# Order of the scaling of y, order of the late loads, and slots of the W1 preparation in a GNN layer with top-2 experts

## The chip, the cores and the metric

One core of one Trainium2 chip. The metric is the device time of one execution in microseconds; the time before is the median of three runs. Five engines have an instruction stream each: TensorE (PE; its weight loads are PEld), VectorE (DVE), ScalarE (ACT), GpSimd (POOL) and SyncE (SP); they wait for each other through semaphores only. SPq and ACTq are DMA issues and register instructions of SyncE and ScalarE.

## The reference

```python
agg = jax.ops.segment_sum(x[src], dst, num_segments=2500)     # of the layernormed x, 80000 edges
h = jax.nn.relu((x + agg) @ W1 + b1)
out = h @ W2 + b2
x = x + out                                                   # x2 below
xt = _layernorm(x)
gate = softmax(xt @ Wg); topv, topi = top_k(gate, 2); topv /= sum(topv) + 1e-6
for e in range(8):                                            # H = 256, D = 512
    h = gelu(xt @ W1[e] + b1[e], approximate=False)
    ye = h @ W2[e] + b2[e]
    out = out + ye * scores[:, e:e + 1]
x = x + out
```

2500 nodes of 512 columns; the experts are computed only for the tokens that chose them.

## The kernel before, in words

All orders are written out by hand; there is no scheduler. Each engine has one program, and semaphores (`S["..."]`) tie them.

*First layer* (to about 120 us): layernorm and first GNN matmul of 20 tiles of 125 nodes.

*Graph stage* (about 120 to 403 us): the adjacency is built as counts in 125 windows of 20 nodes. VectorE makes one-hots for a window (`one_hots`, L1118, up to four windows ahead), TensorE multiplies them (`window`, L1493), ScalarE copies the counts out of PSUM (`take_counts`, L706). Five groups of 25 windows make rounds `it` = 0 to 4, and while round `it` builds its counts, TensorE sums the neighbours of group `it` - 1 (`sums_tile`, L1509) and does the second GNN layer of group `it` - 2 in four parts q (`mlp2`, L1548). The loop over `j` = 0..24 counts the windows of a round. TensorE needs the counts of window w - 2 taken before it starts window w.

*Preparation of the experts' W1*, in the same loop, on fixed `j` (`up_slot`, positions `UP_AT`): each expert's W1 (512 KB) is loaded (`load_up`), its absolute values are summed over the inputs by TensorE (`up_sizes` on ScalarE, `up_sums` on TensorE into bank SM, which `mlp2` uses too), VectorE turns the sums into powers of two and multiplies (`up_scales`, L1165 to L1169), ScalarE rounds to fp16 (`up_high`, L759), VectorE subtracts (`up_low`, L1175), and both parts are stored to DRAM as `up_d` (`store_up`). The inverse scale of each of the 256 hidden columns is stored too (`inverse_d`), to be read back as a column per expert (`up_undo`).

*Routing* (403 to 448 us): top-2, slots, and the tables of tokens in 47 blocks of 128 (44 of them real with these inputs, 3 empty at the end). Meanwhile SyncE stores x2 and its normalised form and loads weights for experts 0 to 5 (`load_expert`: `up_d` and W2, 512 KB each; `AHEAD` = 6). When all stores have landed (`x2_landed`) it issues `eb1_col`, `up_undo`, eight broadcasts of b2 (`b2_all`, 256 KB each) and the weights of experts 6 and 7.

*Block loop* (467 to 642 us), for block k: TensorE does the first expert layer (L1653: 24 matmuls, hidden half m = 0 and then m = 1), turns the tokens of block k + 1 (`turn`, L1630), then does the second layer (L1663: six matmuls), each half of it after VectorE has split gelu's result. ScalarE: `gelu` of both halves (L890), `turned_high` (L864, `xT_hi` for block k + 1), `take_block` (a wait for a gather), the load of the next expert's number into a register (L895), and `scale_rows(k - 1)` (L881): y of the block before times its score. VectorE: `he_hi` (L1347, a cast) and `he_lo` (L1348) per half, `turned_low` (L1328), `split_low` in blocks 2 to 7, then y = PSUM + b2 (L1357). GpSimd scatters y with an add to DRAM (`add_rows`, L645) once it is scaled and SyncE has let it (`rows_free`), and gathers a later block (`gather`, L639). Y has `YB` = 6 buffers.

## Time and profile before

| | us |
|---|---|
| median of three runs | 652.07 |
| the runs | 650.85, 652.07, 655.24 |
| the profiled execution: time | 655.24 |
| the profiled execution: span, first to last instruction | 653.2 |
| busy in the span: PE, PEld | 557.1, 419.4 |
| busy in the span: DVE, ACT, POOL | 465.6, 282.2, 284.5 |
| mean granted TensorE clock | 0.943 |

The profiled execution is one of the three runs, the longest, and 2.0 us of it lie outside its span. Times are counted from the span's start. Busy shares are averages over stages with different limits, so the rows further down are taken stage by stage.

### The profile page before, as it was taken

To read this page: it belongs to the slowest core of one execution; us is meant where nothing else is said; L and a number is where in the kernel's file an instruction comes from. 1 tells how busy PE (TensorE), PEld (TensorE's weight loads), DVE (VectorE), ACT (ScalarE), POOL (GpSimd) and SP (SyncE) were. 2 spreads that over 40 slices of the span, in tenths; PEclk is the share of its full clock that TensorE was granted. 3 is DMA by queue.
4 is the path that set the end of the run, shared out by engine and by line. 5 is a ranking of instruction groups with operands and counts; after the bars stand their busy time and mean duration, and the time that the engine had idled before them with its cause. 6 is when DMAs were issued, how large, how long until landed. Compare 5 with 4: busy or idle time off the path is not lost.

```text
span 653.2 us, 13261 instructions
## 1 busy us (share of the span) xinstructions
PE 557.1 (85%) x4500; PEld 419.4 (64%) x4501; DVE 465.6 (71%) x962; ACT 282.2 (43%) x539; POOL 284.5 (44%) x230
## 2 busy tenths in 40 slices
PE   5788989999899999999999999613399999999970
PEld 3687979666566667766766565613377777777750
DVE  4777978883699999898895531894187666666662
ACT  3464767332433352335323203450255554555552
POOL 4362332130073563346323523215055686868663
PEclk9899899998999999999999999957599999999995
DMA  8253300200223323432222134578445696979776
GB/s 247 90 140 107 87 1 1 76 1 1 64 66 112 111 83 112 127 103 76 95 81 81 48 95 139 214 256 229 158 71 97 124 164 127 162 139 165 147 114 80
DMA packets 40387, 71.70 MB, mean 110 GB/s; under 512 B 12113, under 2 KB 16353, under 8 KB 39794
## 3 DMA queue, kind: packets, MB, share of 16 engines
q0 software_dynamic: 11136, 25.55, 21.6%
q1 hardware_dynamic: 22359, 31.08, 15.4%
q10 hardware_dynamic: 6834, 14.34, 6.9%
q8 instruction: 32, 0.52, 0.3%
q14 instruction: 26, 0.21, 0.1%
HBM read 43.46 MB, written 29.06 MB: 111 GB/s over the span
## 4 chain that ended last, share of the span: by engine, by line
PE 59%; DVE 18%; ACT 6%; DMA 5%; issue 4%; SPq 4%; POOL 1%; ACTq 1%; POOLq 0%; DVEq 0%; PEldq 0%
PE psum L1509 22%; PE psum L1663 12%; PE psum L1493 7%; PE psum L1548 6%; PE psum L1423 5%; PE psum L1653 5%; DVE hot_lo L1118 3%; ACT he L890 3%; DVE hot_key L1118 3%; DMA w_raw<-in_L_ffn_W 2%; DVE he_lo L1348 2%; DVE he_hi L1347 2%; DMA src_i<-in_src 2%; DVE stat L931 1%; PE psum L1401 1%
## 5 line engine op out<-in xcount | busy, mean ns | idle before, releaser
L1118 DVE TENSOR_TENSOR hot_key<-iota_key,key_w 128x1200 f16<-128x1200 f16 x125 | 107.4, 860 | 28.2 <-PE psum L1493 27.2
L706 ACT ACTIVATE counts<-psum 128x400 bf16<-128x400 f32 x125 | 62.1, 507 | 139.7 <-PE psum L1493 138.3
L645 POOL DMA_INDIRECT out_x<-y,target_i x47 | 76.4, 1625 | 65.4 <-ACT y L881 28.6
L1509 PE MATMUL psum<-counts,z_hi 125*128 125x500 bf16 x400 | 102.2, 377 | 2.3 <-ACT h L733 1.7
L1509 PE MATMUL psum<-counts,z_lo 125*128 125x500 bf16 x400 | 101.6, 377 | 0.0
L1493 PE MATMUL psum<-hot_key,hot_lo 128*128 128x200 f16 x750 | 82.8, 250 | 4.3 <-DVE hot_lo L1118 2.2
L1118 DVE TENSOR_TENSOR hot_lo<-iota_lo,lo_w 128x768 f16<-128x768 f16 x125 | 85.4, 683 | 0.0
L1493 PEld LDWEIGHTS psum<-hot_key,hot_lo 128*128 128x128 f16 x750 | 66.2, 98 | 24.8 <-issue 4.0
L890 ACT ACTIVATE he<-psum,eb_col,up_undo 128x128 f32<-128x128 f32 x94 | 42.4, 457 | 73.1 <-PE psum L1653 70.8
L611 POOL TENSOR_TENSOR xt<-xt_whole,xt 125x512 f16<-125x512 f32 x20 | 50.7, 2537 | 49.8 <-DVE xt L1158 38.8
L615 POOL TENSOR_TENSOR x_res<-x_res,b_row 125x512 f32<-125x512 f32 x20 | 31.5, 1580 | 86.6 <-DMA x_res<-in_x 86.6
L1509 PEld LDWEIGHTS psum<-counts,z_lo 125*128 125x128 f16 x400 | 39.3, 98 | 45.7 <-issue 1.1
L1653 PE MATMUL psum<-xT_hi,w_both 128*128 128x128 f16 x704 | 65.6, 223 | 1.1 <-issue 0.7
L1663 PE MATMUL psum<-w_hi,he_hi 128*128 128x512 f32 x88 | 40.6, 461 | 26.0 <-DVE he_lo L1348 22.1
L1653 PE MATMUL psum<-xT_lo,w_both 128*128 128x128 f16 x352 | 62.5, 222 | 0.0
L1653 PEld LDWEIGHTS psum<-xT_hi,w_both 128*128 128x128 f16 x704 | 53.4, 99 | 14.2 <-DVE xT_lo L1328 10.9
L639 POOL DMA_INDIRECT xg<-xt_d,token_i x47 | 48.0, 1022 | 26.0 <-SPq L486 11.9
L1509 PEld LDWEIGHTS psum<-counts,z_hi 125*128 125x128 f16 x400 | 37.9, 98 | 30.8 <-SPq L470 2.0
L1347 DVE CAST he_hi<-he 128x128 fp32r<-128x128 f32 x94 | 25.5, 272 | 42.5 <-ACT he L890 38.8
L1357 DVE TENSOR_TENSOR y<-psum,b_all 128x512 f32<-128x512 f32 x47 | 32.4, 690 | 28.4 <-PE psum L1663 28.4
L577 POOL TENSOR_TENSOR z_lo<-z,z_hi 125x512 f16<-125x512 f32 x20 | 26.7, 1342 | 51.3 <-ACT z L699 51.3
L1663 PEld LDWEIGHTS psum<-w_hi,he_hi 128*128 128x128 f32 x88 | 16.7, 190 | 40.1 <-DVE he_lo L1348 36.6
(265 smaller groups left out, 1135.4 us busy)
## 6 DMA issues: line engine op xcount, KB each, us to landing
x_res<-in_x SPq DMA_DIRECT2D x20, 224.0 KB
out_x<-x SPq DMA_DIRECT2D x20, 224.0 KB
xt_d<-xt SPq DMA_DIRECT2D x20, 224.0 KB
up_raw<-in_L_ffn_W ACTq DMA_DIRECT2D x8, 512.0 KB, 4.1
up_d<-up_split ACTq DMA_DIRECT2D x8, 512.0 KB
w_both<-up_d SPq DMA_DIRECT2D x8, 512.0 KB, 7.5
w_raw<-in_L_ffn_W SPq DMA_DIRECT2D x8, 512.0 KB, 9.0
W_raw<-in_L_gnn_W ACTq DMA_DIRECT2D x2, 1024.0 KB, 6.0
```

Source lines behind the costliest of these rows:

```text
L611: pool.tensor_tensor(xt[:, q, 1], xt_whole[:, n % 2], xt[:, q, 0], ALU.subtract).then_inc(S["xt_ready"], 1)
L639: pool.indirect_dma_start(out=xg[:, k % XB].rearrange("p a d -> p (a d)"), out_offset=None, in_=xt_d[:, :], in_offset=bass.IndirectOffsetO ...
L645: pool.indirect_dma_start(out=out[:, :], in_=y[:, k % YB], in_offset=None, out_offset=bass.IndirectOffsetOnAxis(ap=target_i[:, k:k + 1], a ...
L706: act.activation(counts[:, it % 2, :, place:place + W], psum[:, WIN + w % 2, 0:MW].rearrange("p (w h) -> p h w", w=W), ACT.Copy).then_inc( ...
L890: act.activation(he[:, m], psum[:, 2 + m, 0:B], ACT.Gelu, bias=eb1_col[:, at], scale=up_undo[:, at]).then_inc(S["gelu_ready"], 1)
L1118: ins = dve.tensor_tensor(hot[:, w % RING].rearrange("p s (n two) -> p s n two", two=2), iota[:].rearrange("p (o n two) -> p o n two", o=1 ...
L1347: step(dve.tensor_copy(he_hi[:, m], he[:, m]))
L1493: ins = mm(psum[:, WIN + w % 2, a * MH:(a + 1) * MH], hot_lo[:, w % RING, k], hot_key[:, w % RING, k], start=(k == 0), stop=(k == SL - 1))
L1509: ins = mm(psum[:, AGG + c, 0:GN], half[:, t, c * 128:(c + 1) * 128], counts[0:P, g % 2, t], start=(t == 0 and n == 0), stop=(t == T - 1 a ...
L1548: ins = mm(psum[0:P, bank + b, 0:columns.stop - columns.start], h_[:, k, rows], w_[:, k, columns], start=(k == 0 and n == 0), stop=(k == K ...
L1653: ins = mm(psum[:, 2 + m, 0:B], w1_both[e][:, half, c, cols], x_[:, c], start=(c == 0 and i == 0), stop=(c == KC - 1 and i == 2))
L1663: ins = mm(psum[:, 4], h_[:, m], w_[e][:, m], start=(m == 0 and n == 0), stop=(m == HC - 1 and n == 2))
```

## The change

Four things.

1. In the block loop ScalarE scales y of block k at the end of block k, and waits for it there; before, it scaled y of block k - 1 after the gelus of block k. The load of the expert's number moves from ahead of the scaling to behind it.
2. SyncE issues the weights of experts 6 and 7 first, then `eb1_col`, then the b2 broadcasts. One semaphore (`eb_in`) counts these; ScalarE and VectorE wait for all of it ahead of their block loops, where VectorE waited for b2 before its first y.
3. The W1 preparation uses slots 7, 12, 17 and 22 of rounds 2 and 3, in place of 2, 12 and 20 of rounds 2 to 4. Store of the expert before and load of the next stand in one place (`next_up`). The first load is issued at the start of round 2.
4. Inverse scales are no longer stored and read back: TensorE turns the row into two columns (`up_sums`), and VectorE reads them from PSUM into `up_undo` (`up_scales`). Semaphores of the routing are split and counted anew.

```diff
-UP_AT = (2, 12, 20)
...
         def up_slot(it, j, late=0):
             turn, left = divmod(WG * (it - 2) + j - late, WG)
-            if it < 2 or left not in UP_AT or turn < 0:
-                return None
-            n = len(UP_AT) * turn + UP_AT.index(left)
-            return n if n <= NE else None
+            n = 4 * turn + (left - 7) // 5
+            return n if it >= 2 and left >= 7 and (left - 7) % 5 == 0 and 0 <= n <= NE else None
...
             sp.sem_inc(S["x2_landed"], 1)
-            sp.dma_start(eb1_col[:], eb1.rearrange("e (k p) -> p (e k)", p=128), allow_slow_non_contiguous=True).then_inc(S["eb_in"], 16)
-            sp.dma_start(up_undo[:], inverse_d.rearrange("e (k p) -> p (e k)", p=128), allow_slow_non_contiguous=True).then_inc(S["eb_in"], 16)
-            for e in range(NE):
-                sp.dma_start(b2_all[:, e], eb2[e:e + 1, :].broadcast_to([128, D])).then_inc(S["b2_in"], 16)
             for e in range(AHEAD, NE):
                 load_expert(e)
+            sp.dma_start(eb1_col[:], eb1.rearrange("e (k p) -> p (e k)", p=128), allow_slow_non_contiguous=True).then_inc(S["eb_in"], 16)
+            for e in range(NE):
+                sp.dma_start(b2_all[:, e], eb2[e:e + 1, :].broadcast_to([128, D])).then_inc(S["eb_in"], 16)
...
-            def store_up(e):
-                act.wait_ge(S["up_scaled"], 2 * e + 2)
-                act.dma_start(up_d[e], up_split[:]).then_inc(S["up_out"], 16)
-                act.dma_start(inverse_d[e:e + 1], up_inverse[0:1]).then_inc(S["up_out"], 16)
+            def next_up(e):
+                if e >= 1:
+                    act.wait_ge(S["up_scaled"], 2 * e)
+                    act.dma_start(up_d[e - 1], up_split[:]).then_inc(S["up_out"], 16)
+                if e + 1 < NE:
+                    load_up(e + 1)
...
-            act.wait_ge(S["undo_ready"], 1)
+            act.wait_ge(S["eb_in"], 16 * (NE + 1))
...
             for k in range(NB):
+                expert = act.value_load(expert_i[0:1, k:k + 1], min_val=0, max_val=NE - 1)
                 for m in range(HC):
...
-                if k + 1 < NB:
-                    expert = act.value_load(expert_i[0:1, k + 1:k + 2], min_val=0, max_val=NE - 1)
-                if k >= 1:
-                    scale_rows(k - 1)
-            scale_rows(NB - 1)
+                act.wait_ge(S["y_taken"], k + 2)
+                act.activation(y[:, k % YB], y[:, k % YB], ACT.Copy, scale=slot_score[:, k:k + 1]).then_inc(S["y_scaled"], 1)
...
             def up_scales(n):
                 dve.wait_ge(S["up_summed"], n + 1)
+                if n < NE:
+                    dve.tensor_scalar(up_inverse[:], psum[:, SM, 0:H], LEAST, None, ALU.max).then_inc(S["up_read"], 1)
                 if n >= 1:
-                    dve.wait_ge(S["up_out"], 32 * n)
...
+                    dve.tensor_scalar(up_undo[:, HC * (n - 1):HC * n].bitcast(I32), psum[:, SM, H:H + HC].bitcast(I32),
+                                      -1, (254 - UP) << 23, ALU.mult, ALU.add).then_inc(S["up_read"], 1)
...
             def up_sums(n, taken):
                 pe.wait_ge(S["x2_ready"], taken)
+                if n >= 1:
+                    pe.wait_ge(S["up_scaled"], 2 * n - 1)
+                    for m in range(HC):
+                        ins = mm(psum[:, SM, H + m:H + m + 1], up_inverse[0:1, m * 128:(m + 1) * 128], ones[0:1], start=True, stop=True)
```

Three places show the new order. In the rows, brackets name the semaphores that an instruction waits for, and line numbers are those of each kernel's own file (L895 and L871 are the load of the expert's number, L881 and L882 the scaling, L890 and L877 the gelu).

ScalarE in the middle of the block loop, before:

```order
L864 ACTIVATE xT_hi<-psum 128x512 [waits turned]
L895 TENSOR_LOAD expert_i [waits xg_in_e]
L895 ISA x2
L881 ACTIVATE y<-y,slot_score 128x512 [waits y_taken]
L890 ISA [waits he_ready,up_done]
L890 ACTIVATE he<-psum,eb_col,up_undo 128x128
```

and now:

```order
L855 ACTIVATE xT_hi<-psum 128x512 [waits turned]
L882 ACTIVATE y<-y,slot_score 128x512 [waits xg_in_e,y_taken]
L871 TENSOR_LOAD expert_i
L871 ISA x2
L877 ISA [waits he_ready,up_done]
L877 ACTIVATE he<-psum,eb_col,up_undo 128x128
```

The scaling stands between xT_hi and the next gelu in both, but before it is that of the block before, whose y is long there, and now it is that of the same block; the load has moved behind it.

SyncE behind the last stores of x2, before:

```order
L487 DMA eb_col<-in_L_ffn_b 128x16x1 [waits x2_out_d,spare_out,x2_out_c,x2_out_a,x2_out_b]
L488 DMA up_undo<-inverse_d 128x16x1
L490 DMA b_all<-in_L_ffn_b 128x512 x8
L438 DMA w_both<-up_d 128x2048
L439 DMA w_raw<-in_L_ffn_W 128x2x512
```

and now:

```order
L434 DMA w_both<-up_d 128x2048 [waits x2_out_d,spare_out,x2_out_c,x2_out_a,x2_out_b]
L435 DMA w_raw<-in_L_ffn_W 128x2x512
L434 DMA w_both<-up_d 128x2048
L435 DMA w_raw<-in_L_ffn_W 128x2x512
L485 DMA eb_col<-in_L_ffn_b 128x16x1
L487 DMA b_all<-in_L_ffn_b 128x512 x8
```

The four weight loads stand first, and the load of up_undo is gone.

VectorE in one expert's up_scales (up_raw is the expert's W1, up_inverse its scales, up_undo the columns; hot_key and hot_lo are one window's one-hots), before:

```order
L1118 TENSOR_TENSOR hot_key<-iota_key,key_w 128x1200 [waits win_done]
L1118 TENSOR_TENSOR hot_lo<-iota_lo,lo_w 128x768
L1165 TENSOR_SCALAR up_inverse<-psum 128x256 [waits up_out,up_summed]
L1167 TENSOR_SCALAR up_inverse<-up_inverse 128x256 [waits up_read]
L1169 TENSOR_TENSOR up_raw<-up_raw,up_inverse 128x1024 [waits dve_step]
```

and now:

```order
L1102 TENSOR_TENSOR hot_key<-iota_key,key_w 128x1200 [waits win_done]
L1102 TENSOR_TENSOR hot_lo<-iota_lo,lo_w 128x768
L1148 TENSOR_SCALAR up_inverse<-psum 128x256 [waits up_summed]
L1150 TENSOR_SCALAR up_undo<-psum 128x2
L1154 TENSOR_SCALAR up_inverse<-up_inverse 128x256 [waits up_read]
L1156 TENSOR_TENSOR up_raw<-up_raw,up_inverse 128x1024 [waits dve_step]
```

One small read of PSUM has come in, and the wait for the store is gone.

## Rows read from the trace of the kernel before

**Rows 1.** Windows of the graph stage: stretch; length, busy of PE, PEld, DVE, ACT, POOL, PEclk, DMA, GB/s

```profile
240.00:300.00 60.00, 58.39 (x407) 40.01 (x405) 54.88 (x102) 21.72 (x40) 25.66 (x12) 1.00 0.31 97
300.00:357.00 57.00, 56.10 (x385) 37.28 (x383) 48.59 (x90) 18.27 (x36) 23.80 (x11) 1.00 0.28 92
```

**Rows 2.** Chain of waits through one block (start us, us, what)

```profile
541.24 1.65 PE psum L1663 x6
542.90 0.70 PE psum L1653 x12
...
543.74 0.47 ACT he L890
...
544.84 1.20 PE psum L1663 x4
```

**Rows 3.** Timeline of the same block (start us, us, instruction)

```profile
543.12 0.69 DVE L1357 TENSOR_TENSOR y<-psum,b_all 128x512 f32<-128x512 f32 x1 [0.66 <-PE psum L1663]
...
544.77 0.59 ACT L864 ACTIVATE xT_hi<-psum 128x512 f16<-128x512 f32 x1
...
545.25 0.72 ACT L881 ACTIVATE y<-y,slot_score 128x512 f32<-128x512 f32 x1
```

**Rows 4.** Timeline, y of blocks 1 and 43

```profile
475.29 0.69 DVE L1357 TENSOR_TENSOR y<-psum,b_all 128x512 f32<-128x512 f32 x1 [0.57 <-PE psum L1663]
...
633.78 0.69 DVE L1357 TENSOR_TENSOR y<-psum,b_all 128x512 f32<-128x512 f32 x1 [0.66 <-PE psum L1663]
```

**Rows 5.** Timeline at the start of the block loop

```profile
441.26 0.41 SPq L487 DMA_DIRECT2D eb_col<-in_L_ffn_b  x1
...
442.80 7.23 SPq L490 DMA_DIRECT2D b_all<-in_L_ffn_b  x8
...
451.67 0.51 SPq L439 DMA_DIRECT2D w_raw<-in_L_ffn_W  x1
...
465.33 1.06 ACT L744 ACTIVATE w_hi<-w_raw 128x1024 fp32r<-128x1024 f32 x1 [1.51 <-DMA w_raw<-in_L_ffn_W]
466.32 0.81 ACT L890 ACTIVATE he<-psum,eb_col,up_undo 128x128 f32<-128x128 f32 x2
```

**Rows 6.** Windows of the same stretch

```profile
441.26:450.00 8.74, 5.46 (x70) 5.46 (x71) 7.28 (x17) 0.98 (x2) 6.88 (x6) 0.56 0.69 133
450.00:464.00 14.00, 0.72 (x13) 0.55 (x10) 0.00 (x0) 1.06 (x1) 1.90 (x2) 0.71 0.99 366
```

**Rows 7.** Timeline of the last block

```profile
641.56 0.68 DVE L1357 TENSOR_TENSOR y<-psum,b_all 128x512 f32<-128x512 f32 x1
...
642.28 0.72 ACT L881 ACTIVATE y<-y,slot_score 128x512 f32<-128x512 f32 x1 [1.11 <-DVE y L1357]
```

**Rows 8.** ScalarE's loads of the expert's number: in the loop, at its entry (ns min/median/max)

```profile
L895 ACTq TENSOR_LOAD <-expert_i x46: 272/278/796, 466.6 to 637.1; - x46
...
L883 ACTq TENSOR_LOAD <-expert_i x1: 480/480/480, 465.4 to 465.4; - x1
```

**Rows 9.** Window of the block loop, from block 1 to block 43

```profile
474.18:631.91 157.73, 147.31 (x1593) 117.25 (x1594) 106.75 (x256) 84.90 (x168) 106.32 (x80) 1.00 0.75 134
```

**Rows 10.** The casts he_hi by their line

```profile
L1347 DVE CAST he_hi<-he x94: 214/227/561, 466.8 to 640.2; 128x128 fp32r<-128x128 f32 x94
```

**Rows 11.** VectorE's two long instructions per expert, by tile

```profile
L1169 DVE TENSOR_TENSOR up_raw<-up_raw,up_inverse x8: 1224/1226/2201, 186.6 to 335.5; 128x1024 f32<-128x1024 f32 x8
...
L1175 DVE TENSOR_TENSOR up_split<-up_raw,up_split x8: 1192/1192/1221, 196.6 to 343.4; 128x1024 f16<-128x1024 f32 x8
```

**Rows 12.** Timeline, the first layer's scales turned into columns

```profile
24.21 1.05 PE L1393 MATMUL psum<-ones,w_inverse 1*128 1x1 f32 x8
```

**Rows 13.** Windows in the first layer, for the granted clock

```profile
42.00:46.00 4.00, 1.77 (x16) 1.52 (x14) 3.93 (x4) 0.80 (x2) 3.13 (x3) 1.00 0.69 143
46.00:50.00 4.00, 3.93 (x20) 3.94 (x21) 3.90 (x5) 2.42 (x6) 1.16 (x1) 0.57 0.28 74
59.00:63.00 4.00, 3.65 (x33) 3.40 (x31) 3.96 (x10) 1.02 (x2) 1.16 (x1) 1.00 0.94 259
```

More of the change, by code:

```diff
@@ L820, in _ @@
                             std2(g - back, q)
-                    if it == 1 and j == 24:
-                        act.wait_ge(S["gate_parts"], 1)
+                    if it == 2 and j == 0:
                         load_up(0)
@@ L826, in _ @@
                         up_sizes(n)
-                    n = up_slot(it, j, 5)
-                    if n is not None and n < NE:
-                        store_up(n)
                     n = up_slot(it, j)
-                    if n is not None and n + 1 < NE:
-                        load_up(n + 1)
+                    if n is not None:
+                        next_up(n)
                     n = up_slot(it, j, 2)
@@ L1208, in _ @@
                     n = up_slot(it, j, 4) if it < G else None
-                    if n is not None and n < NE:
+                    if n is not None:
                         up_scales(n)
@@ L1573, in up_sums @@
                 pe.wait_ge(S["x2_ready"], taken)
[L1574 to L1576 removed]
+                if n >= 1:
+                    pe.wait_ge(S["up_scaled"], 2 * n - 1)
+                    for m in range(HC):
+                        ins = mm(psum[:, SM, H + m:H + m + 1], up_inverse[0:1, m * 128:(m + 1) * 128], ones[0:1], start=True, stop=True)
+                if n < NE:
+                    pe.wait_ge(S["up_rounded"], 2 * n + 1)
+                    for k in range(KC):
+                        ins = mm(psum[:, SM, 0:H], part16[:].broadcast_to([128, 128]), up_abs[:, k], start=(k == 0), stop=(k == KC - 1))
                 ins.then_inc(S["up_summed"], 1)
[L1578 removed]
+                up_reads[0] = min(2 * n + 1, 2 * NE)
             up_reads = [0]
@@ L1601, in _ @@
                     n = up_slot(it, j) if it < G else None
-                    if n is not None and n < NE:
-                        up_sums(n, 4 * g + (0, 2, 3)[n % 3])
+                    if n is not None:
+                        up_sums(n, 4 * g + 1 + min(n % 4, 2))
                     if j % 5 < 4:
```

48 lines of the change are left out of this document (17 added, 31 removed).

## The prediction

> **What bounds the kernel now.** I read the stages first, as windows [rows 1]. In the graph stage TensorE is the bound: from 240 to 300 us it works 58.4 of 60 us, and VectorE, at 54.9 of 60, is close behind. From 300 to 357 us the two have 56.1 and 48.6 of 57 us. So anything the change moves there has little room on VectorE, and a gain would have to come from TensorE's own work. Two other places leave room: the start of the block loop and the loop itself.
>
> The chain of waits through one block [rows 2] shows the loop. TensorE does the second layer of block k (L1663, 1.65 us) and the first half of the first layer of block k+1 (L1653, 0.70 us); then ScalarE's gelu starts 2.50 us after the block's start (543.74 against 541.24), VectorE splits its result, and TensorE starts the next second layer at 544.84: 3.60 us a block. ScalarE's scaling of y is not in that chain. The timeline [rows 3] says why: VectorE writes y of block k at 543.12, while ScalarE goes on to the gelu at 543.74, and scales that y only at 545.25, behind its copy xT_hi. Over the whole loop y of block 1 starts at 475.29 and y of block 43 at 633.78 [rows 4]: 158.49 us for 42 intervals, 3.774 each. So 0.17 us a block, 7.3 us in all, is other delay: waits for buffers and for the casts of VectorE.
>
> The start of the loop [rows 5]: SyncE issues the small loads at 441.26, the eight loads of b2_all from 442.80, and the weights of experts 6 and 7 last (the fourth at 451.67). ScalarE rounds expert 7 at 465.33, for 1.06 us, and the first gelu starts at 466.32. The DMA engines are 0.69 busy (133 GB/s) up to 450 us and 0.99 busy (366 GB/s) from there to 464 us [rows 6].
>
> **The change, part 1: the order in the block loop.** In the changed kernel the scaling of y(k) stands ahead of the gelu of block k+1, and the load of the expert's number between them. ScalarE therefore waits for y(k), and its two gelus, xT_hi and through them VectorE's split and TensorE's second layer are queued behind that wait. Counted from a block's start D: y starts at D+1.88 (543.12 less 541.24) and takes 0.69. The scaling starts 0.72 after y does (641.56 and 642.28 in the last block [rows 7]), at D+2.60. Then the gelu:
> - lower bound: only ScalarE's datapath counts. An instruction of 0.59 us let the next begin 0.48 later (544.77 and 545.25 [rows 3]), so the scaling, 0.72 long, lets the gelu begin 0.61 later, at D+3.21.
> - with the load of the expert's number: it takes 278 ns as a rule [rows 8] and is handled in ScalarE's order. At the loop's entry, where the same sequence of load and gelu stands without other work in it, the gelu came 0.99 after the start of the activation ahead of it (465.33 and 466.32 [rows 5]), with a load of 480 ns [rows 8]. Less the 0.20 that this load was longer, that is 0.79; I add 0.04 for the second wait (he_ready), an estimate: 0.83, gelu at D+3.43.
>
> From the gelu to the next second layer it is 1.10 (543.74 to 544.84 [rows 2]). So an interval is 4.31 at the least and 4.53 by the nearer row. I take the second, since the load's registers are what addresses the gelu's operands, and it must be done first. What hid the scaling so far was TensorE's own 2.5 us; the cover was used up by y alone (D+2.57), hence nearly the whole scaling goes on the path. TensorE then idles about 1 us a block.
>
> Of the 0.17 us of other delay most goes: a longer interval gives GpSimd's chain, 106.3 us busy in the loop of 157.7 [rows 9], more room. But the casts he_hi (L1347), 227 ns as a rule and up to 561 ns [rows 10], are slow just where GpSimd's scatter (L645) is at work, and that scatter now follows the scaling at a nearly fixed distance. I leave 0.07: 4.60 an interval. 42 x 4.60 = 193.2, against 158.5: **+34.7**. Bounds: 42 x 4.31 = 181.0, +22.5; and with every block's cast slow by the full 0.33 (561 less 227), 42 x 4.86 = 204.1, +45.6. The three empty blocks at the end (7.78 us from y of 43 to the last y) get the same order; each grows by about 1.0, an estimate from the same 0.72 and 0.83 less what they idle now: **+3**. The first interval runs at the low clock and is late on TensorE anyway: 0. The tail behind the last y is the same in both.
>
> The Trainium skill ("ScalarE: Activation LUTs", What ACT_TABLE_LOAD costs) says that back-to-back ACTIVATEs overlap by about 93 ns; rows 3 show 0.11. By that rule alone the gelu would follow the scaling after 0.63 and the part would be an estimated +24; the load between them is why I stay above it.
>
> **Part 2: the loads at the start of the loop.** SyncE now issues the four weight loads first (0.44 to 0.56 us each before), then eb1_col and b2_all; the load of the inverse scales is gone. ScalarE waits for the last b2_all ahead of its first gelu, and its two roundings move in front of that wait, where they lie beside the transfers. Moved between 441.26 and 464: 133 x 8.74 + 366 x 14.0 = 6.3 MB [rows 6]. The DMA engines get 2 MB to do two microseconds into it, instead of idling behind slowly issued small loads. At 366 GB/s from 442.3 on, 6.3 MB end at 459.5: gelu 1 at 459.5 instead of 466.3, **-7**. Bounds: -1.5 if the transfers end when they do now (only the 1.06 us of rounding and part of a small load go), -9 at 400 GB/s. The gather of block 0 now competes with the weights; it has some 8 us to spare ahead of 459. VectorE's wait for b2_all moves ahead of its first split and ends no later than ScalarE's.
>
> **Part 3: preparing the experts' W1 in the graph stage.** Four experts are prepared in each of two rounds, in place of three, three and two. Per expert VectorE multiplies (1.23 us) and subtracts (1.19 us) [rows 11] and has two shorter instructions, some 3.6 us. Its round from 240 to 300 us gets one more, and that round has 5.1 us free; the next one loses as much. ScalarE loses 8 small DMA issues. The columns of inverse scales are 16 matmuls of one column on TensorE, the bound here. The first layer's scales are turned in the same way: four logical matmuls, eight in the trace, 1.05 us [rows 12]. Sixteen cost 4.2 us at most, and nothing at the least if their weight loads hide under the matmuls around them; a pair has only its first load to hide, so I take 3. VectorE's 8 small reads of them are within its free time. Nothing else leaves TensorE, so a gain is excluded but for fractions; a further loss, 0 to 5, comes where VectorE's lead over TensorE is used up, at the wait for x2_ready ahead of the column sums: I take 1. In all **+4**, bounds 0 and +9. The store of one expert stands two windows ahead of the next rounding; ScalarE waits there, but TensorE needs its counts only two windows later. The renamed semaphores cost nothing.
>
> **Sum.** 34.7 + 3 - 7 + 4 = +34.7. On the profiled execution (span 653.2, time 655.2) that gives a span of 688 and a time of 690; that execution lies 3.2 above the median, 652.1, so the forecast for the median is 652.1 + 34.7 = **687 us**.
>
> **Rivals.**
> - *The load is hidden.* ScalarE's sequencer runs the load while the scaling is at work, and the interval is 4.31 plus 0.05: 42 x 4.36 = 183.1, ten less than in the sum: 677. For it: the load ran beside other instructions in the loop so far. Against: the 0.99 at the loop's entry. Chance 0.2.
> - *The casts collide in every block.* The scatter locks in behind the scaling, and the second he_hi of each block ends late by about 0.3; 42 x 0.27 more: 698. For it: slow casts stand in the loop already [rows 10]. The Trainium skill ("SBUF — State Buffer", SBUF: two separate sides) has VectorE and GpSimd share one port pair under an exclusive lock; by that rule a fixed distance means a fixed loss or none. Against: the second cast has 0.2 us of slack before TensorE needs it. Chance 0.13.
> - *VectorE becomes the bound in the graph stage*, with up to 5 us more, or the transfers of part 2 end as late as now: 691 to 693. Chance 0.1 together.
> - *TensorE's clock falls.* With 1 us idle in 4.6 it could drop to 1.2 GHz, and a block would cost some 2 us more: about 770. Against: from 59 to 63 us TensorE was busy 3.65 of 4 and kept 2.4 GHz; it lost it only after 1.77 of 4 (42 to 46, then 0.57 granted) [rows 13]. Busy 3.5 of 4.6 lies nearer the first. Chance 0.02.
> - *Not slower: the scaling fits in.* The cost per block is what y and its scaling end later than the first half of TensorE's first layer; if TensorE were the later of the two, as in the first block at the low clock, where the gelu came only 1.2 us after y, part 1 would be 0, and -7 + 4 would stay: 649, or under 645 if part 3 hides too. It decides in favour of the change if y and scaling are done by D+2.5; the rows say D+3.3. Chance 0.07.
>
> **Numbers.** The rest, 0.48, is the forecast, 687. The range goes from the hidden load with a good start (673) to colliding casts (699). About 1% is what a measurement can tell from no change. Faster by over 1% 0.02, within 0.05, slower 0.93.
>
> **What would show it.** In the changed kernel's profile: the scaling of y before each gelu with ScalarE idle ahead of it, released by VectorE's y, 40 times and more; that scaling in the chain of waits; an interval of y of 4.5 to 4.7; TensorE idle about 1 us a block, released by he_lo; first gelu near 459, waiting for b_all. The forecast is wrong if the interval stays below 4.0, or the first gelu comes after 464, or the stage up to 403 us grows by more than 9.

## The result and the profile after

| | before | after |
|---|---|---|
| median, us (4 runs each, same chip) | 652.34 | 697.31 |
| lowest and highest run | 650.85, 655.24 | 695.49, 701.21 |
| span of the profiled execution | 653.2 | 696.4 |
| its time | 655.24 | 698.51 |

The changed kernel is slower: ratio 1.0692, 95% interval 1.0633 to 1.0752, or 45 us. The forecast was 687, 10 us less, inside its range of 673 to 699. The spans differ by 43.2 us, and the trace says where they lie. Line numbers from here on are those of the kernel whose rows are shown.

The page of the changed kernel: the busy time of each engine (share of the span, instructions), the chain that ended last by engine, and two groups (busy us, mean ns | idle before and its releaser).

```profile
PE 561.5 (81%) x4532; PEld 424.0 (61%) x4533; DVE 461.8 (66%) x969; ACT 280.5 (40%) x539; POOL 278.8 (40%) x230
...
PE 49%; DVE 24%; ACT 9%; issue 6%; SPq 4%; DMA 4%; ACTq 2%; DVEq 1%; POOL 1%; POOLq 0%
...
L1652 PE MATMUL psum<-w_hi,he_hi 128*128 128x512 f32 x88 | 40.3, 458 | 57.4 <-DVE he_lo L1334 55.8
...
L882 ACT ACTIVATE y<-y,slot_score 128x512 f32<-128x512 f32 x47 | 33.9, 722 | 115.2 <-DVE y L1341 112.8
```

No engine has much more work than before. What grew is waiting: ScalarE stands idle 115 us ahead of its scalings (L882), nearly all of it for VectorE's y, and TensorE 57 us ahead of its second layer, for he_lo.

One quiet block in the chain of waits (start us, us, what), which answers to [rows 2]:

```profile
526.86 0.70 DVE y L1341
...
527.59 0.34 ACT y L882
...
527.96 0.15 ACTq L871
...
528.38 0.47 ACT he L877
...
528.87 0.24 DVE he_hi L1333
...
529.13 0.32 DVE he_lo L1334
...
529.49 1.67 PE psum L1652 x6
...
531.36 0.70 DVE y L1341
```

Everything is now in one row: second layer, y, the scaling with the load of the expert's number (L871), gelu, split, second layer. From y to y it is 4.50 us (526.86 to 531.36), where it was 3.60 by [rows 2]. The timeline of the same block (start us, us, instruction [idle before <- releaser]) shows the wait of each engine:

```profile
527.59 0.72 ACT L882 ACTIVATE y<-y,slot_score 128x512 f32<-128x512 f32 x1 [2.44 <-DVE y L1341]
...
529.49 0.50 PE L1652 MATMUL psum<-w_hi,he_hi 128*128 128x512 f32 x1 [1.04 <-DVE he_lo L1334]
```

The whole loop, as [rows 4] have it for before, is y of block 1 and y of block 43:

```profile
476.36 0.69 DVE L1341 TENSOR_TENSOR y<-psum,b_all 128x512 f32<-128x512 f32 x1 [0.74 <-PE psum L1652]
...
673.73 0.69 DVE L1341 TENSOR_TENSOR y<-psum,b_all 128x512 f32<-128x512 f32 x1 [0.65 <-PE psum L1652]
```

That is 197.37 us against 158.49, +38.9. The start of the loop, which answers to [rows 5], from SyncE's queue (SPq) and ScalarE:

```profile
446.18 0.35 SPq L434 DMA_DIRECT2D w_both<-up_d  x1
...
448.78 8.26 SPq L487 DMA_DIRECT2D b_all<-in_L_ffn_b  x1
...
467.80 0.80 ACT L877 ACTIVATE he<-psum,eb_col,up_undo 128x128 f32<-128x128 f32 x2 [7.56 <-DMA b_all<-in_L_ffn_b]
```

And two windows over it (stretch, length, busy of PE, PEld, DVE, ACT, POOL, PEclk, DMA share, GB/s), for [rows 6]:

```profile
446.20:455.00 8.80, 3.41 (x41) 3.42 (x42) 8.04 (x23) 2.37 (x4) 6.78 (x7) 0.50 0.88 327
455.00:466.90 11.90, 3.70 (x43) 3.22 (x40) 1.01 (x3) 2.49 (x3) 1.62 (x2) 0.64 0.92 290
```

SyncE gets to this place at 446.18 instead of 441.26. From there the first gelu comes after 21.62 us (467.80), and came after 25.06 (466.32). The transfers move 327 x 8.8 + 290 x 11.9 = 6.3 MB, and the gelu waits for the last b2_all. The 43.2 us, then:

| stretch | before | after | difference | forecast |
|---|---|---|---|---|
| up to SyncE's first issue after x2_landed | 441.26 | 446.18 | +4.9 | +4 |
| from there to y of block 0 | 29.31 | 25.81 | -3.5 | -7 |
| y of block 0 to y of block 1 | 4.72 | 4.37 | -0.35 | 0 |
| y of block 1 to y of block 43 | 158.49 | 197.37 | +38.9 | +34.7 |
| y of block 43 to the last y | 7.78 | 11.77 | +4.0 | +3 |
| tail | 11.6 | 10.9 | -0.7 | 0 |

The first line is less sure than it looks, as two traces of one and the same stage differ by as much. In five kernels (before and four of the experiments) everything ahead of SyncE's first issue is as before, and it comes at 439.49 to 446.92, 442.8 in the mean; in five in which it is as in the changed kernel it comes at 443.18 to 446.18, mean 444.6. The last sum of neighbours starts at 399.51 to 405.78 (mean 402.7) in the first five and at 405.13 to 408.63 (mean 406.8) in the others. The second line is steady: 28.2 to 29.5 us in the four of the first five kernels that keep ScalarE's roundings ahead of its first gelu, 25.6 to 27.0 in the changed five.

Where the loop's 197 us depart from 42 even intervals is worth a look. The 35 intervals from block 8 on take 160.37 us, 4.58 each. The seven ahead of them take 37.0, 5.29 each. In those the gelu starts 1.82 to 2.16 us after y, not 1.50. One of them in the timeline, and ScalarE's load of the expert's number in that block and in the quiet block above (ns min/median/max, start us):

```profile
491.66 0.68 DVE L1341 TENSOR_TENSOR y<-psum,b_all 128x512 f32<-128x512 f32 x1
...
491.77 0.99 POOL L634 DMA_INDIRECT xg<-xt_d,token_i  x1 [0.30 <-issue]
...
492.38 0.72 ACT L882 ACTIVATE y<-y,slot_score 128x512 f32<-128x512 f32 x1 [2.58 <-DVE y L1341]
...
493.60 0.81 ACT L877 ACTIVATE he<-psum,eb_col,up_undo 128x128 f32<-128x128 f32 x2 [0.50 <-PE psum L1642]
```
```profile
L871 ACTq TENSOR_LOAD <-expert_i x1: 765/765/765, 492.4 to 492.4; - x1
```
```profile
L871 ACTq TENSOR_LOAD <-expert_i x1: 336/336/336, 527.6 to 527.6; - x1
```

The profile puts the 0.50 us ahead of the gelu down to TensorE's first layer (L1642), which had been done since about 492.6. Releasers are inferred, so the true one can be another, and what stands between scaling and gelu on ScalarE's queue is the load: 0.77 us long here, 0.34 there. GpSimd's gather (L634) is at work beside the long one; whether it is the cause is taken up with the experiments.

### The profile page after: what moved, and what is told of

Read it like the earlier page. It is cut to its first block, busy times and chain, and to the rows that moved or that the text cites. A ratio compares the mean times of both kernels' runs of the same rounds, so it can differ in the third digit from the quotient of the medians.

```text
span 696.4 us, 13316 instructions
## 1 busy us (share of the span) xinstructions
PE 561.5 (81%) x4532; PEld 424.0 (61%) x4533; DVE 461.8 (66%) x969; ACT 280.5 (40%) x539; POOL 278.8 (40%) x230
## 4 chain that ended last, share of the span: by engine, by line
PE 49%; DVE 24%; ACT 9%; issue 6%; SPq 4%; DMA 4%; ACTq 2%; DVEq 1%; POOL 1%; POOLq 0%
PE psum L1493 20%; PE psum L1652 9%; PE psum L1477 7%; PE psum L1532 5%; DVE y L1341 4%; PE psum L1407 4%; DVE hot_key L1102 4%; DVE hot_lo L1102 3%; ACT he L877 3%; ACT y L882 3%; DVE he_lo L1334 2%; DVE he_hi L1333 2%; SPq L487 2%; DMA src_i<-in_src 2%; ACTq L871 1%
## 5 line engine op out<-in xcount | busy, mean ns | idle before, releaser
L1102 DVE TENSOR_TENSOR hot_key<-iota_key,key_w 128x1200 f16<-128x1200 f16 x125 | 113.7, 909 | 32.7 <-PE psum L1477 31.8
L640 POOL DMA_INDIRECT out_x<-y,target_i x47 | 74.7, 1589 | 107.2 <-ACT y L882 70.8
L1102 DVE TENSOR_TENSOR hot_lo<-iota_lo,lo_w 128x768 f16<-128x768 f16 x125 | 81.2, 650 | 0.0
L882 ACT ACTIVATE y<-y,slot_score 128x512 f32<-128x512 f32 x47 | 33.9, 722 | 115.2 <-DVE y L1341 112.8
L1333 DVE CAST he_hi<-he 128x128 fp32r<-128x128 f32 x94 | 22.5, 240 | 75.6 <-ACT he L877 75.6
L610 POOL TENSOR_TENSOR x_res<-x_res,b_row 125x512 f32<-125x512 f32 x20 | 34.8, 1746 | 86.0 <-DMA x_res<-in_x 86.0
L1642 PE MATMUL psum<-xT_hi,w_both 128*128 128x128 f16 x704 | 65.8, 222 | 2.9 <-DVE xT_lo L1315 2.7
L1642 PEld LDWEIGHTS psum<-xT_hi,w_both 128*128 128x128 f16 x704 | 53.5, 100 | 15.7 <-issue 11.9
L1642 PE MATMUL psum<-xT_lo,w_both 128*128 128x128 f16 x352 | 62.6, 222 | 0.0
L606 POOL TENSOR_TENSOR xt<-xt_whole,xt 125x512 f16<-125x512 f32 x20 | 43.1, 2156 | 45.6 <-DVE xt L1142 34.9
L634 POOL DMA_INDIRECT xg<-xt_d,token_i x47 | 47.0, 999 | 23.9 <-issue 14.0
L1341 DVE TENSOR_TENSOR y<-psum,b_all 128x512 f32<-128x512 f32 x47 | 32.4, 690 | 34.7 <-PE psum L1652 34.7
```

The source lines that it names most:

```text
L606: pool.tensor_tensor(xt[:, q, 1], xt_whole[:, n % 2], xt[:, q, 0], ALU.subtract).then_inc(S["xt_ready"], 1)
L634: pool.indirect_dma_start(out=xg[:, k % XB].rearrange("p a d -> p (a d)"), out_offset=None, in_=xt_d[:, :], in_offset=bass.IndirectOffsetO ...
L640: pool.indirect_dma_start(out=out[:, :], in_=y[:, k % YB], in_offset=None, out_offset=bass.IndirectOffsetOnAxis(ap=target_i[:, k:k + 1], a ...
L882: act.activation(y[:, k % YB], y[:, k % YB], ACT.Copy, scale=slot_score[:, k:k + 1]).then_inc(S["y_scaled"], 1)
L1102: ins = dve.tensor_tensor(hot[:, w % RING].rearrange("p s (n two) -> p s n two", two=2), iota[:].rearrange("p (o n two) -> p o n two", o=1 ...
L1333: step(dve.tensor_copy(he_hi[:, m], he[:, m]))
```

## The experiments

**One part at a time.** Four kernels, each the kernel before with one part of the change. The first has part 1 alone:

```diff
-            expert = act.value_load(expert_i[0:1, 0:1], ...)
             for k in range(NB):
+                expert = act.value_load(expert_i[0:1, k:k + 1], ...)
...
-                if k + 1 < NB:
-                    expert = act.value_load(expert_i[0:1, k + 1:k + 2], ...)
-                if k >= 1:
-                    scale_rows(k - 1)
-            scale_rows(NB - 1)
+                scale_rows(k)
```

> The kernel before with part 1 alone: ScalarE scales y of block k at the end of block k and loads the expert's number behind it; loads, slots and inverse scales as before. If the loop's order is what costs (the theory), the interval of y is 4.50 in the quiet blocks and 5.1 in blocks 2 to 8, as in the changed kernel, and the kernel is 41 to 45 us slower than before. Rival: the loop's loss comes with the other parts (late weights, b2 waited for as a whole): then the interval stays under 4.2 and the loss under 25 us.

Measured: 694.89 against 654.13, ratio 1.0609 (1.0562 to 1.0657), +40, just under the 41 to 45 that had been expected. From y of block 1 (478.21) to y of block 43 (675.90) it takes 197.69 us, as in the changed kernel (197.37), and the intervals have nearly the same pattern: up to 5.26 in blocks 3 to 9, 4.50 where it is quiet. Part 1 is nearly the whole of the result.

The second has the new order of the loads and the waits for b2_all that go with it:

```diff
+            for e in range(AHEAD, NE):
+                load_expert(e)
             sp.dma_start(eb1_col[:], ...)
             sp.dma_start(up_undo[:], ...)
             for e in range(NE):
                 sp.dma_start(b2_all[:, e], ...)
-            for e in range(AHEAD, NE):
-                load_expert(e)
...
+            act.wait_ge(S["b2_in"], 16 * NE)
```

> The kernel before with part 2 alone: weights of experts 6 and 7 first, then eb1_col, up_undo and the b2 broadcasts, all of b2 waited for ahead of the block loop. Theory: the DMA engines are the bound behind x2_landed, so the first gelu comes 3 to 4 us earlier after x2_landed than before (21.5 against 25.1) and the kernel is 2 to 4 us faster. Rival: the forecast's 7 us, of which the changed kernel lost half to something else. Second rival: no gain at all, 0 to +1.

Measured: 652.88 against 654.13, ratio 0.9979 (0.9950 to 1.0008): not to be told from nothing. SyncE's queue and ScalarE's first gelu in its timeline:

```profile
441.09 0.35 SPq L438 DMA_DIRECT2D w_both<-up_d  x1
...
443.54 9.01 SPq L490 DMA_DIRECT2D up_undo<-inverse_d  x1
452.59 3.35 SPq L492 DMA_DIRECT2D b_all<-in_L_ffn_b  x1
```
```profile
466.38 0.81 ACT L891 ACTIVATE he<-psum,eb_col,up_undo 128x128 f32<-128x128 f32 x2 [13.02 <-DMA b_all<-in_L_ffn_b]
```

The gelu comes 25.3 us after SyncE's first issue, as before (25.06), and the 2 to 4 us that had been expected are not there. An issue that takes 0.44 to 0.7 us elsewhere took 9.01 here. It stood behind the four weight loads and eb1_col, which comes in pieces of one element. SyncE could so begin with b2_all only 11.5 us after the first weights. Two windows over what follows show the DMA engines with time to spare, at 190 and 279 GB/s:

```profile
455.00:460.00 5.00, 0.00 (x0) 0.00 (x0) 0.49 (x3) 0.00 (x0) 0.00 (x0) 0.69 0.76 190
460.00:464.00 4.00, 0.00 (x0) 0.00 (x0) 0.00 (x0) 0.00 (x0) 0.00 (x0) 0.50 0.79 279
```

In the changed kernel up_undo is not loaded at all (part 4), SyncE begins with b2_all 2.6 us after the first weights, and the gelu comes after 21.62. So it seems that the new order of the loads pays only together with part 4; no run has the two alone.

The third and the fourth have parts 3 and 4: the times at which an expert's W1 is prepared, with each store moved to the next expert's slot, and the inverse scales turned into columns on the chip.

```diff
-            if it < 2 or left not in UP_AT or turn < 0:
-                return None
-            n = len(UP_AT) * turn + UP_AT.index(left)
-            return n if n <= NE else None
+            n = 4 * turn + (left - 7) // 5
+            return n if it >= 2 and left >= 7 and (left - 7) % 5 == 0 and 0 <= n <= NE else None
```

> The kernel before with the slots 7, 12, 17, 22 of two rounds and store and next load in one place, inverse scales still through DRAM. If the slots cost through VectorE's lead, the stretch up to the last neighbour sum is 1 to 4 us longer and the kernel as much slower; if the changed kernel's 4.9 us there come from the columns on TensorE, this kernel is within 1 us of before.

```diff
+                if n >= 1:
+                    pe.wait_ge(S["up_scaled"], 2 * n - 1)
+                    for m in range(HC):
+                        ins = mm(psum[:, SM, H + m:H + m + 1], up_inverse[0:1, m * 128:(m + 1) * 128], ones[0:1], ...)
...
-            sp.dma_start(up_undo[:], inverse_d.rearrange("e (k p) -> p (e k)", p=128), ...)
```

> The kernel before with the inverse scales turned into columns by TensorE (16 matmuls of one column) and read from PSUM by VectorE, slots as before, no inverse in DRAM. Forecast's term: +3 in the graph stage, less about 1 at the start of the block loop for the small load that is gone. Rival: the weight loads hide under other matmuls and nothing is lost: -1 to 0.

Measured: 657.05, ratio 1.0035 (1.0006 to 1.0064), and 657.11, ratio 1.0067 (1.0040 to 1.0095). By the ratios they cost some 2 and 4 us, and the second is more than the 2 us that had been expected. In their profiles the last sum of neighbours starts at 402.00 and 404.06, inside the spread of the unchanged stage, so the traces do not show where the time goes. The four ratios less one add up to 0.0609 - 0.0021 + 0.0035 + 0.0067 = 0.0690, and the whole change measured 0.0692. Each of them is known to 2 or 3 us only, so the sum leaves room for what the traces show at the start of the loop, where parts 2 and 4 are worth more together (-3.5) than alone.

**The load of the number, or the scaling?** The changed kernel with the load moved ahead of the wait for y and the scaling, which stays where it is:

```diff
-                expert = act.value_load(expert_i[0:1, k:k + 1], ...)
...
+                if k + 1 < NB:
+                    expert = act.value_load(expert_i[0:1, k + 1:k + 2], ...)
                 act.wait_ge(S["y_taken"], k + 2)
                 act.activation(y[:, k % YB], y[:, k % YB], ACT.Copy, scale=slot_score[:, k:k + 1])...
```

> The changed kernel with one thing moved: the load of the next expert's number stands ahead of the wait for y and the scaling, not behind it. Theory: in the changed loop the scaling costs 0.72 a block and the load behind it 0.14 to 0.2 in quiet blocks and 0.4 to 0.6 more where GpSimd's gather runs beside it (blocks 2 to 8, and near an expert's change). Then the interval falls from 4.50 to 4.36 in quiet blocks, the 5.1 of blocks 2 to 8 goes to 4.5, and the kernel takes 683 to 687. Rival: the long intervals come from VectorE's split_low and slow casts: then blocks 2 to 8 stay at 5.0 and the kernel at 690 or more.

Measured: 684.22 against 653.00, ratio 1.0480 (1.0429 to 1.0531). The scaling of block 17's y, which starts at 545.71, and the gelu behind it:

```profile
546.44 0.72 ACT L884 ACTIVATE y<-y,slot_score 128x512 f32<-128x512 f32 x1 [2.41 <-DVE y L1343]
547.07 0.79 ACT L877 ACTIVATE he<-psum,eb_col,up_undo 128x128 f32<-128x128 f32 x2
```

The gelu follows the scaling by 0.63 instead of 0.79, in every block, and the interval is 4.31 to 4.32 where it is quiet. So of part 1's cost some 13 us (697.3 less 684.2) are the load behind the scaling, and the rest, some 27, is the scaling itself on the path. Had a releaser other than the load held the gelu, TensorE's first layer for one, moving the load would not have brought it forward.

**What made the issue of 8.26 us, and does it cost?** The changed kernel with eb1_col ahead of the weights:

```diff
+            sp.dma_start(eb1_col[:], ...).then_inc(S["eb_in"], 16)
             for e in range(AHEAD, NE):
                 load_expert(e)
-            sp.dma_start(eb1_col[:], ...).then_inc(S["eb_in"], 16)
```

> The changed kernel with eb1_col issued ahead of the weights of experts 6 and 7. In the changed kernel SyncE's issue of the first b2 broadcast took 8.3 us, behind the 2048 small pieces of eb1_col that waited behind 2 MB of weights. Theory A: the DMA engines are the bound anyway (0.99 busy), so that stall costs nothing and the first gelu comes at most 1 us earlier. Theory B: the stall costs, and the first gelu comes 3 us earlier or more. Either way SyncE's long issue should be gone.

Measured: 698.67, ratio 1.0702 (1.0651 to 1.0753), the same as the changed kernel. SyncE's eight issues of b2_all (ns min/median/max, first and last start), in the changed kernel and here:

```profile
L487 SPq DMA_DIRECT2D b_all<-in_L_ffn_b x8: 432/434/8264, 448.8 to 459.9; - x8
```
```profile
L487 SPq DMA_DIRECT2D b_all<-in_L_ffn_b x8: 463/498/1205, 448.2 to 452.2; - x8
```

The long issue is gone, so it was eb1_col's pieces behind the weights that held SyncE. The last b2_all is issued 7.7 us earlier, and the first gelu is where it was, 467.84, which is 22.8 us after SyncE's first issue (445.04), so it gained nothing. In the changed kernel the long issue costs nothing, then: while it lasted, from 450 to 455 us, the DMA engines had work and moved 398 GB/s. In the kernel with part 2 alone, where they ran short of work, it is likely that it did cost.

**Is there a gain at that place?** The kernel before, its load order untouched, with ScalarE's rounding of experts 6 and 7 moved out of the way of the first gelu into blocks 4 and 5:

```diff
-            for e in range(AHEAD, NE):
-                split_high(e)
...
+                if 4 <= k < 4 + NE - AHEAD:
+                    split_high(k - 4 + AHEAD)
```

> A candidate on the kernel before: its order of loads and scaling, but ScalarE's rounding of W2 of experts 6 and 7 moves from ahead of the block loop into blocks 4 and 5. The first gelu then waits for the two small loads only, not for the weights that land last. Expected: first gelu near 451 in place of 466, first y held by b2 until about 457, and the kernel 9 to 13 us faster than before. Rival: GpSimd's scatter, whose chain is behind for most of the loop, takes it back by late buffers: under 4 us faster.

Measured: 641.88 against 653.00, ratio 0.9819 (0.9780 to 0.9858), 11 us less: faster than both kernels. Its first gelu and its first y:

```profile
449.77 0.81 ACT L888 ACTIVATE he<-psum,eb_col,up_undo 128x128 f32<-128x128 f32 x2 [2.51 <-PE psum L1653]
```
```profile
457.95 0.69 DVE L1357 TENSOR_TENSOR y<-psum,b_all 128x512 f32<-128x512 f32 x1 [6.08 <-DMA b_all<-in_L_ffn_b]
```

The first gelu needs neither the weights of experts 6 and 7 nor b2_all. Before, it stood behind the roundings of these weights, and so behind their loads. With the roundings away it starts at 449.77 instead of 466.32, and y of block 0 then waits 6.08 us for b2_all. y of block 43 is at 622.72 instead of 633.78 [rows 4]; 1.8 of these 11 us lie ahead of SyncE's first issue, in the stage that nobody changed. The change went the other way and let the first gelu wait for b2_all as well.

**Is there a place for the scaling that costs nothing?** The kernel before with the scaling of the last y between the two gelus:

```diff
                 for m in range(HC):
...
+                    if m == 0 and k >= 1:
+                        scale_rows(k - 1)
                     at = bass.ds(expert * HC + m, 1)
                     act.activation(he[:, m], ...)
...
-                if k >= 1:
-                    scale_rows(k - 1)
```

> The kernel before with the scaling of y(k-1) between the two gelus of block k, the load of the expert's number as before. If what costs in the changed kernel is that the first gelu stands behind y and its scaling, this order should cost next to nothing: the first gelu keeps its time, the second has about 0.7 us of slack until TensorE needs its half; interval 3.6 to 3.75, kernel within 5 us of before. Rival: any earlier place of the scaling in ScalarE's row costs most of its 0.72 us: +25 us or more.

Measured: 663.28 against 653.00, ratio 1.0147 (1.0098 to 1.0196), more than had been expected. ScalarE's timeline of a block, and TensorE's two first matmuls of the halves of the second layer:

```profile
543.86 0.46 ACT L890 ACTIVATE he<-psum,eb_col,up_undo 128x128 f32<-128x128 f32 x1 [2.22 <-PE psum L1653]
544.22 0.71 ACT L881 ACTIVATE y<-y,slot_score 128x512 f32<-128x512 f32 x1
544.83 0.45 ACT L890 ACTIVATE he<-psum,eb_col,up_undo 128x128 f32<-128x128 f32 x1
```
```profile
544.96 0.50 PE L1663 MATMUL psum<-w_hi,he_hi 128*128 128x512 f32 x1
545.91 0.50 PE L1663 MATMUL psum<-w_hi,he_hi 128*128 128x512 f32 x1
```

The first gelu keeps its place, but the second comes 0.97 us behind it, and TensorE, which has 0.7 us of work from the first half, starts the second half 0.95 later. That is 0.26 us a block: the quiet interval is 3.86 instead of 3.60, or 10.9 us in 42. From y of block 1 to y of block 43 it is 165.87, 7.4 more than before, as part of the other delay goes.

**Why are blocks 2 to 8 slower?** Two edits of the changed kernel. One has GpSimd issue its gather later in the first eight blocks, so that it is not at work during ScalarE's load:

```diff
                 if k + XB < NB:
+                    if k < 8:
+                        pool.wait_ge(S["gelu_ready"], HC * (k + 2) + 1)
                     gather(k + XB)
```

> The changed kernel with one thing different: for the first eight gathers in the block loop GpSimd waits until the gelu two blocks on has begun, so that no gather runs while ScalarE loads an expert's number in blocks 2 to 8. Theory: in those blocks the load takes 0.77 us instead of 0.32 because GpSimd's gather is at work beside it, and this puts 0.45 us on the path of each. Then the loads there take 0.28 to 0.33, the gelu follows y by 1.50 instead of 1.95 to 2.16, and six or seven intervals lose 0.4 to 0.6 each: 2.5 to 4 us less than the changed kernel, 693 to 695. Rival: it is the transfers themselves (the scatter's and the gather's rows in flight, or SyncE's waits) that slow the load, whenever the gather is issued: the loads stay at 0.77 and the time at 697.

Measured: 695.04 against 652.01, ratio 1.0673 (1.0595 to 1.0751). Against the changed kernel's 1.0692 the medians do not settle 2 us, so the trace has to. Block 4 of it, and its load:

```profile
487.76 0.68 DVE L1343 TENSOR_TENSOR y<-psum,b_all 128x512 f32<-128x512 f32 x1
...
488.31 1.58 POOL L640 DMA_INDIRECT out_x<-y,target_i  x1 [2.00 <-SPq L500]
...
489.21 0.81 ACT L879 ACTIVATE he<-psum,eb_col,up_undo 128x128 f32<-128x128 f32 x2
```
```profile
L873 ACTq TENSOR_LOAD <-expert_i x1: 275/275/275, 488.5 to 488.5; - x1
```

In blocks 2 to 7 the loads take 275 to 282 ns, the gelu starts 1.45 us after y, and the intervals of blocks 3 to 7 are 4.61 to 4.76 instead of 5.09 to 5.24. That is 2.4 us in these five. From y of block 1 to y of block 43 it is 194.62 us, 2.75 less in all: the clock did not fall in this run either (1.1 us, see below), but behind y of blocks 9 and 11 loads of 949 and 661 ns stand that took 318 and 336 in the changed kernel.

It looks as if the gather had slowed the load. The load behind y of block 1 says otherwise. GpSimd's scatter (L640) and gather (L634) around it and the load (L871, L873), in the changed kernel and in this one:

```profile
474.29 1.73 POOL L640 DMA_INDIRECT out_x<-y,target_i  x1 [17.36 <-ACT y L882]
476.32 1.00 POOL L634 DMA_INDIRECT xg<-xt_d,token_i  x1 [0.30 <-issue]
```
```profile
L871 ACTq TENSOR_LOAD <-expert_i x1: 635/635/635, 477.1 to 477.1; - x1
```
```profile
471.45 1.73 POOL L640 DMA_INDIRECT out_x<-y,target_i  x1 [17.49 <-PE psum L1621]
476.07 0.99 POOL L634 DMA_INDIRECT xg<-xt_d,token_i  x1 [2.88 <-ACT he L879]
```
```profile
L873 ACTq TENSOR_LOAD <-expert_i x1: 637/637/637, 474.3 to 474.3; - x1
```

In the first the gather is at work when the load begins, in the second it has not been issued, and the load is as long. What the two have in common is the scatter, which ended 1.1 us before. This holds throughout. Of the changed kernel's loads 16 begin 0.5 to 1.25 us after the end of a scatter; they take 495 to 985 ns and mostly end about 1.7 us after it, and three of them (581, 589 and 627 ns) have no gather beside them. The other 29 that come behind a scatter take 273 to 336. In the kernel with the later gather the loads behind y of blocks 42 and 45, 937 and 967 ns, have none either. The gather stands in that place so often because GpSimd as a rule issues it 0.3 us after the scatter. The edit moved the scatter as well (488.31 in the block above, beside the load, where in the changed kernel it had ended 0.9 us before), and that fits the short loads. What is left of the scatter in that time that a load of one number has to wait for, the traces do not show.

Part of what is left above 4.5 in these blocks is the other edit's:

```diff
-                if 2 <= k < NE:
-                    split_low(k)
...
                 dve.tensor_tensor(y[:, k % YB], psum[:, 4], b2_all[...], ALU.add).then_inc(S["y_taken"], 1)
+                if 2 <= k < NE:
+                    split_low(k)
```

> The changed kernel with VectorE's split of an expert's w2 (1.22 us in each of blocks 2 to 7) moved from ahead of the block's y to behind it. Theory: it delays y a little (about 0.15 us a block), so the intervals of blocks 2 to 7 lose 0.1 to 0.2 each and the whole about 1 us: 696. If the split is what makes those six intervals 0.6 longer than the quiet ones, they fall to 4.5 and the time by 4 us, to 693. Rival: behind y the split lies ahead of he_hi of the next block, 1.5 us after y, and 0.69 plus 1.22 us of VectorE's work do not fit in there: the cast comes 0.4 later, intervals stay or grow, 697 to 700.

Measured: 692.58, ratio 1.0638 (1.0547 to 1.0729), an interval that overlaps the changed kernel's, so the trace is read here too. VectorE's split behind y:

```profile
488.38 1.22 DVE L1216 TENSOR_TENSOR w_lo<-w_raw,w_hi 128x1024 fp32r<-128x1024 f32 x1
```

It ends at 489.60, just before the cast he_hi starts (489.71), so it fits in where VectorE waited for the gelu anyway, and the expected rival, that it does not fit, is refuted. The intervals of blocks 4 to 7 are 4.36 to 4.43, and 193.62 us pass between the two y. This is more than the split, as the phase moved too: behind y of blocks 3 to 6 the loads take 277 to 283 ns, since they now begin beside a scatter or 1.9 us and more after its end, and the clock did not fall. Against the kernel with the later gather, whose loads are as short, these intervals are 0.24 to 0.33 shorter, and that is the split. In the changed kernel itself y follows the gelu by 3.15 us in blocks 2 to 7 and by 3.0 where it is quiet, so there it costs 0.15.

## Why the prediction came out as it did

**The order in the block loop (+34.7, measured +38.9; alone, +40).** The mechanism was right: y, then the scaling, then the load and the gelu in one row, TensorE idle about 1 us for he_lo. Its pieces were borne out one by one. The scaling starts 0.73 after y (forecast 0.72), the quiet interval is 4.50 (forecast 4.53), and without the load behind the scaling it is 4.31, the lower bound. (The estimate of +24 beside that bound is +23 by its own sum: 2.60 + 0.63 + 1.10 gives 4.33 an interval, 181.9 in 42.) The mis-sized term was the 0.07 us a block of other delay, 2.9 us in 42 intervals; it measured 197.37 - 42 x 4.50 = 8.4. That is more than the 7.3 of before, most of which the forecast let go. I had put it down to the casts he_hi, and they were not it:

```profile
L1333 DVE CAST he_hi<-he 128x128 fp32r<-128x128 f32 x94 | 22.5, 240 | 75.6 <-ACT he L877 75.6
```

Their mean is 240 ns, and six of 94 take over 0.3 us, where it was 18 before. The delay is made of three things. The load of the number takes 0.64 to 0.99 us instead of about 0.32 ahead of blocks 2 to 8, and 0.50 to 0.89 behind y of blocks 16, 19, 25, 33, 35, 37 and 42; these are the loads that begin 0.5 to 1.25 us after a scatter's end. [rows 8] showed 796 ns for before; I read it as a rare case, since nothing on the path hung on it then. The split of w2 ahead of y takes 0.15 us in six blocks. And once the clock fell:

```profile
504.00:508.00 4.00, 2.94 (x32) 2.50 (x33) 3.28 (x7) 1.42 (x4) 2.16 (x2) 1.00 0.43 83
508.00:512.00 4.00, 2.14 (x14) 1.66 (x12) 1.55 (x5) 1.85 (x4) 1.63 (x2) 0.82 0.55 122
512.00:516.00 4.00, 3.42 (x36) 2.65 (x34) 1.36 (x4) 1.91 (x4) 1.74 (x3) 0.75 0.70 129
```
```profile
510.37 2.78 PE psum L1652 x6
```

The second layer of block 8 took 2.78 us instead of 1.67, at the lower of the two levels (1.2 GHz) for part of it; TensorE had been busy 2.94 of the 4 us before. It came back to 2.4 GHz and did not fall again in the loop. The sum for blocks 2 to 8: 7 x 4.5 = 31.5, 3.5 for the loads (the gelu starts 0.32 to 0.66 us later behind y than 1.50), 6 x 0.15 = 0.9 for the splits, 1.1 for the clock: 37.0, as measured. The 35 intervals behind them have 2.9 us above 4.50, of which some 2.5 are the seven later loads.

The Trainium skill bears on this in two places. "SBUF — State Buffer", Who interferes with whom, says that only VectorE's and GpSimd's shared ports cause contention and gives ScalarE ports of its own. By that rule ScalarE's load would wait for nobody; it took 273 to 336 ns in 29 places and 495 to 985 in 16 that follow a scatter of GpSimd, so here the measurement decides. What the two have in common is not settled. "DMA: Bandwidth & Descriptors", Latency and other measured facts, gives a floor of about 600 ns for a tensor load; the loads here have a median of 322 and a minimum of 273, below it.

**The start of the loop (-7, measured -3.5; alone, -1.3 with an interval that reaches zero).** The step that failed was "at 366 GB/s from 442.3 on, 6.3 MB end at 459.5". The 6.3 MB were right. The rate was not: 327 and 290 GB/s, 306 in the mean from 446.2 to 466.9. 366 was the rate of a stretch that held little but b2_all and weights. In the changed kernel it was 398 from 450 to 455 us, but 293 from 455 to 460 with the DMA engines as busy, and less at both ends. What took the engines' time there, the pieces of eb1_col or the gathers of the first blocks, no run takes apart. The start was 4.9 us later as well. So the first gelu came at 467.80, and the text had said that it would be wrong if that came after 464: on that count it was. The step is worth 3.5 us of 45, so it moved the time little. The bound of -1.5 held. (The bound of -9 at 400 GB/s is 8.3 by its own sum: 442.3 + 15.7 = 458.0 instead of 466.3.) That half of the gain came at all hangs on part 4, as the load order alone brought none. Missed altogether was what the place was worth: 11 us lay in letting the first gelu wait for nothing that it does not need.

**Preparing W1 (+4, measured +4.9 in the pair of traces, +2.3 and +4.4 by the ratios of the two halves alone).** The forecast fits, but its closeness is in part luck: the means of five traces each differ by 1.9 us at SyncE's first issue and by 4.1 at the last sum of neighbours, and single traces of one stage by 3 to 7. The last sum starts 7.1 later (401.58, 408.63) in the pair, so the stage did not grow by more than 9. Whether it is TensorE's columns or VectorE's lead is not shown.

**The empty blocks (+3, measured +4.0)** and the tail (0, -0.7) need no more words.

**The rivals.** "The load is hidden" is refuted: it would have given 4.36 and 677; with the load truly out of the way the interval is 4.31 and the time 684. "The casts collide in every block" would have given 698, close to the 697.3 measured, but its mechanism did not occur: the slow casts are fewer than before, 6 of 94. A fixed distance to the scatter did cost time, but through ScalarE's load. The rival "VectorE becomes the bound" had a second half, that the transfers end late, which came true in part. "TensorE's clock falls" happened for about 3 us of 197, worth 1.1 us and not 2 a block. "Not slower: the scaling fits in" failed at its own point of decision: y and scaling were done 0.73 + 0.72 = 1.45 us after y began, long after TensorE's first half.

## What to carry to other kernels

Work that waits for the end of the chain (here y) must not stand on an in-order engine ahead of work that begins the next turn of the chain; 0.72 us of scaling cost 0.71 a block so, and the small load behind it 0.19 more when nothing disturbed it. Where an engine's wait is moved ahead of the first use, ask what that first use needs: leaving it only its own operands was worth 11 us, and ordering the transfers otherwise, with the same bytes, brought nothing by itself that could be measured. An instruction that is off the path with a long maximum (a load of 272 ns as a rule, 796 at most) needs a price for its long cases once it is put on the path: here 16 of 47 were long. And an edit that moves one instruction out of the way moves its neighbours too; look for a case that has one without the other before naming the cause.

## What the runs showed of the hardware

- ScalarE's load of a register from SBUF takes 273 to 336 ns as a rule, and 495 to 985 where it begins 0.5 to 1.25 us after the end of GpSimd's scatter (DMA_INDIRECT to DRAM, 1.6 us); then it mostly ends some 1.7 us after that end, with a gather beside it (635 ns) or without (637). Beside the scatter itself it took 275.
- An issue on SyncE's queue behind eb1_col, whose pieces are of one element, and behind four weight loads took 8.26 and 9.01 us; with eb1_col ahead of the weights the longest was 1.2.
- TensorE is busy 147 of the 197 us of the changed loop, and its granted clock is below full in one place of it, at 0.82 and 0.75 in the windows from 508 to 512 and from 512 to 516 us.
